# Fifth pass of the routed second layer over 128 rows instead of 64

## What was changed

The stationary operand and the weights of the fifth matmul of each segment's second layer take all 128 partitions instead of partitions 0 to 63. The other 64 partitions hold the low part of the inner values again and the weights' other part, so that this part's product is added. Tiles, buffers and all other instructions stay.

```diff
                          (innerT_hi[0:IA, b, 0, :], weights_of(down_lo[0:IA])),
                          (innerT_hi[:, b, 1, :], weights_of(down_pair)),
                          (innerT_lo[0:IA, b, 0, :], weights_of(down_hi[0:IA])),
-                         (innerT_lo[0:IR, b, 1, :], weights_of(down_pair[0:IR]))]
+                         (innerT_lo[:, b, 1, :], weights_of(down_pair))]
                 for j, (t, w) in enumerate(terms):
```

## What the kernel has to compute

```python
x = x + ffn(cond(x))              # 1024 tokens, width 256
# cond: a 256x256 layer with a rank-16 adapter out of 8, picked by adapter_idx
# ffn, on h = cond(x): a router picks 4 of 16 experts for each token
g = jnp.einsum('nh,ehi->eni', h, w_gate)                        # i = 176
u = jnp.einsum('nh,ehi->eni', h, w_up)
y = jnp.einsum('eni,eih->enh', jax.nn.silu(g) * u, w_down)      # the second layer: contracts 176
routed = jnp.einsum('enh,ne->nh', y, comb)
shared = jax.nn.silu(h @ sh_gate) * (h @ sh_up) @ sh_down       # 704 inner columns
out = routed + jax.nn.sigmoid(h @ sh_gate_w) * shared
```

## The kernel as it stood

| what | value |
|---|---|
| time, median of 3 runs | 239.99 us (237.88 to 240.16) |
| the profiled execution's own time | 242.13 us |
| its span | 240.3 us |
| PE busy | 195.4 us (81%), 1069 matmuls |
| DVE / ACT / POOL busy | 173.4 / 114.5 / 120.8 us |
| L1460, all five forms, x47 each | first starts at 104.3 us, last at 215.0 us |

### Profiler output for the unedited kernel

How to read it: one execution, slowest core, us unless ns; L and a number is a source line. 1 busy time by engine, 2 the same in 40 slices (tenths; PEclk the granted TensorE clock), 3 DMA queues, 4 the chain that set the end, 5 groups by cost and what they waited for, 6 DMA issues and landing times.

```text
span 240.3 us, 4128 instructions
## 1 busy us (share of the span) xinstructions
PE 195.4 (81%) x1069; PEld 158.1 (66%) x1069; DVE 173.4 (72%) x462; ACT 114.5 (48%) x282; POOL 120.8 (50%) x145
## 2 busy tenths in 40 slices
PE   6799999799975925999999998979999999970000
PEld 6687788578754704888887787768788888850000
DVE  0555396968999695689999986647577787750893
ACT  2436998295734406267766654544544444410000
POOL 5003176776982981196767717776554444541000
PEclk9799999999998875699999999999999999995555
DMA  6999999980002311492121103444421211124972
GB/s 161 308 340 338 337 253 229 212 247 0 1 0 76 145 44 45 152 346 72 45 67 46 44 25 109 157 153 132 132 90 65 70 67 61 52 72 147 376 299 89
DMA packets 26142, 33.66 MB, mean 140 GB/s; under 512 B 4536, under 2 KB 21768, under 8 KB 25864
## 3 DMA queue, kind: packets, MB, share of 16 engines
q1 hardware_dynamic: 21568, 24.66, 34.4%
q0 software_dynamic: 3072, 8.39, 10.7%
q10 hardware_dynamic: 1480, 0.34, 0.7%
HBM read 22.91 MB, written 6.29 MB: 122 GB/s over the span
## 4 chain that ended last, share of the span: by engine, by line
PE 24%; DVE 22%; POOL 20%; issue 20%; DMA 6%; ACT 5%; ACTq 1%; SPq 0%; POOLq 0%; DVEq 0%
POOL picks L565 12%; PE acc L1176 6%; POOL rows L556 6%; PE gate_ps L1422 4%; DVE x_sb L1157 4%; PE acc L1460 3%; PE gate_ps L1176 3%; PE up_ps L1176 3%; DMA pick_sb<-picks 3%; DVE tile_hot L970 3%; DMA router_sb<-in_L_ffn_router_w_dram 3%; DVE lane_hot L967 2%; POOL down_lo L572 2%; DVE inner_lo L912 2%; DVE up_ps L905 2%
## 5 line engine op out<-in xcount | busy, mean ns | idle before, releaser
L565 POOL DMA_INDIRECT picks<-y,slot_dest x32 | 31.8, 994 | 34.2 <-DVE y L1124 31.7
L556 POOL DMA_INDIRECT rows<-h_rows,slot_token x32 | 31.8, 994 | 27.1 <-PE up_ps L1392 12.8
L1036 DVE TENSOR_TENSOR hg_lo<-hs,hg_hi 128x256 fp32r<-128x256 f32 x47 | 25.3, 538 | 12.9 <-ACT hg_hi L730 12.2
L1422 PE MATMUL gate_ps<-routed_gu_hi,hg_hi 128*128 x94 | 27.4, 373 | 6.0 <-ACT hg_hi L730 5.5
L786 ACT ACTIVATE r_silu<-gate_ps 128x176 f32<-128x176 f32 x47 | 14.9, 317 | 29.7 <-PE gate_ps L1422 28.1
L1422 PE MATMUL gate_ps<-routed_gu_hi,hg_lo 128*128 x94 | 24.1, 338 | 0.1
L1124 DVE SCALAR_TENSOR_TENSOR y<-acc,weights,y 128x256 f32 x47 | 22.6, 480 | 2.2 <-PE acc L1460 1.3
L524 POOL TENSOR_TENSOR routed_gu_lo<-routed_gu,routed_gu_hi 128x704 fp32r<-128x704 f32 x11 | 18.7, 1707 | 10.7 <-ACT routed_gu_hi L684 10.7
L1422 PE MATMUL gate_ps<-routed_gu_lo,hg_hi 128*128 x94 | 23.0, 327 | 0.0
L709 ACT ACTIVATE hs<-up_ps 128x256 f32<-128x256 f32 x32 | 12.2, 383 | 22.2 <-PE up_ps L1392 22.2
L730 ACT ACTIVATE hg_hi<-hs 128x256 fp32r x47 | 19.3, 412 | 2.8 <-PE gate_ps L1422 1.0
(11 more groups left out here) (204 smaller groups left out, 498.6 us busy)
## 6 DMA issues: line engine op xcount, KB each, us to landing
pick_sb<-picks SPq DMA_DIRECT2D x8, 512.0 KB, 7.6
routed_gu<-in_L_ffn_w_gate_dram SPq DMA_DIRECT2D x8, 352.0 KB, 5.6
routed_gu<-in_L_ffn_w_up_dram SPq DMA_DIRECT2D x8, 352.0 KB, 6.5
down_short<-in_L_ffn_w_down_dram SPq DMA_DIRECT2D x2, 1024.0 KB, 18.3
y<-zeros SPq DMA_DIRECT2D x2, 1024.0 KB, 7.6
down_w<-in_L_ffn_w_down_dram SPq DMA_DIRECT2D x1, 1792.0 KB, 14.5
y<-zeros SPq DMA_DIRECT2D x12, 128.0 KB, 2.0
x_sb<-in_x_dram SPq DMA_DIRECT2D x2, 512.0 KB, 6.0
```

Source lines behind the costliest of these rows:

```text
L556: nc.gpsimd.indirect_dma_start(rows[:, t % ROWS, :], None, h_rows, bass.IndirectOffsetOnAxis(ap=slot_token[:, t:t + 1], axis=0)).then_inc( ...
L565: nc.gpsimd.indirect_dma_start(picks, bass.IndirectOffsetOnAxis(ap=slot_dest[:, t:t + 1], axis=0), y[:, t % RING, :], None).then_inc(sent[ ...
L1036: nc.vector.tensor_tensor(hg_lo[:, v % 2, :, :].rearrange("p k s -> p (k s)"), hs[:, bass.ds(ring[v], 1), :, :].rearrange("p o k s -> p (o ...
L1422: mm = nc.tensor.matmul(rgu_ps[b][:, 0:2 * I], h[:, b, k, :], w[:, bass.ds(expert[v], 1), k, :].rearrange("p o c -> p (o c)"), start=n == ...
```

## On the chip

New time over old: 0.9639, so faster.

| what | before | changed |
|---|---|---|
| time, median | 239.56 us (237.88 to 240.16, 4 runs) | 230.74 us (230.30 to 232.11, 4 runs) |
| ratio, 95% interval | | 0.9639 (0.9588 to 0.9690) |
| the profiled execution's own time / span | 242.13 / 240.3 us | 231.09 / 229.2 us |
| PE busy | 195.4 us | 183.9 us |
| DVE / ACT / POOL busy | 173.4 / 114.5 / 120.8 us | 169.7 / 114.6 / 124.2 us |

The forecast was 234.3 us with a range of 232.3 to 237.3; the kernel is faster than the whole range. The two profiled executions are 11.1 us apart in span, the medians 8.8 us: the profiled one of before, which isn't among the four in the table, lay 2.6 us above their median. So single stretches of the two traces may be compared, but their total overstates the gain.

The account below looks back on a forecast made before the run. TensorE was taken to set the pace late in the segment loop; 5.0 us there plus 0.5 to 1 us around 140 us made about 5.7 us, 239.99 less 5.7 giving 234.3 us, range 232.3 to 237.3.

Parts of the forecast that it names:

- The mechanism: Fifth matmul, late segments: time goes to entering and leaving the 64-row shape, where weight load and matmul don't overlap.
- likelier way to little gain: The gap belongs to waits or the switch to the next weights; time stays near 240 us; within 1%: chance 0.10.
- the saving per segment: Around the fifth matmul of late segments: 0.10 in front plus 0.11 to 0.17 us behind, near 0.25 us.
- the twenty sends at the end: Sends between 171.27 and 214.65 us, all released by TensorE's pace: 20 x 0.25 = 5.0 us saved.
- That VectorE would not bind: Late segments: VectorE waits 7.8 us in 15 times, so it doesn't bind at 1.92 us a segment.
- The early segments: Between 108 and 138 us VectorE is full in every slice, so a faster TensorE waits there.
- the few behind them, around 140 us: Few segments where GpSimd's first send waits for a result: 0.5 to 1 us saved.
- The middle: Before 171.27 us GpSimd's sends and gathers run back to back, 2.56 us apart; a faster TensorE waits there.
- the way to the slower side: Extra active rows lower TensorE's clock over the loop; a tenth costs 4.3 us, giving 244.3 us; slower by over 1%: 0.03.

## Afterwards

### Why the time fell by more than was forecast

The main cause: a matmul that contracts 64 rows, between matmuls of 112 and 128, makes TensorE cross into another shape and back, and each crossing costs 0.19 us. Two crossings a segment made 0.38 us: late segments took 2.17 us with 64 rows and take 1.79 us with 128. Where TensorE sets the pace, in the last twenty of 47 segments, nearly all of this reaches the end. With 128 rows in those segments alone the kernel took 232.93 us against 240.42, 7.5 us less (ratio 0.9636), where the whole change took 8.8 us off (0.9639).

**The mechanism was right.** The forecast said that the gap came from entering and leaving the 64-row shape and not from the columns. With a second 64-row matmul apart from the first, four crossings, a segment took 2.55 us; (2.55 - 1.79) / 4 is 0.19 us, the same as (2.17 - 1.79) / 2. With the two 64-row matmuls next to one another, two crossings, it took 2.16 us. With 96 rows in the fifth matmul it took 1.79 us and the gap was gone, so the gap didn't belong to the waits or to the switch to the next weights, which are the same there; that was the forecast's likelier way to little gain. By the Trainium skill, "TensorEngine Tiling (Array Packing)", section "Key Properties", changing the tiling mode, and not just the tile, drains TensorE. The traces agree in kind and show what it costs here, 0.19 us each way; that a matmul of 64 rows enters such a mode is inferred from these times.

**The step that failed is the saving per segment.** The forecast had "near 0.25 us a segment": 0.10 ahead of the fifth matmul and 0.11 to 0.17 behind it. Measured it is 0.38, in three parts: 0.10 ahead (0.22 to 0.12), 0.19 behind (0.31 to 0.12), and a third part of 0.09 to 0.10 that the forecast didn't count, from the first to the second group of the next segment's matmuls (0.42 us before, 192.84 to 193.26; 0.33 us after, 190.53 to 190.86). The matmul right behind a crossing has its weights loaded under it and not ahead, and so lasts 0.38 instead of 0.28 us. That is true on the way in, where the row of the fifth matmul showed it, and as much on the way out, where it hides in a row that holds two matmuls. For the second part the forecast allowed 0.14 to 0.20 us of spacing to remain, without a reason, though the spacing of undisturbed matmuls, 0.12 us, stood in the same rows. For the twenty sends at the end this makes 43.4 - 36.6 = 6.8 us instead of 5.0. It isn't 20 x 0.38 = 7.6, as the first and the last gaps between these sends hardly shrank (2.93 to 2.87 us, and 1.26 both times).

**That VectorE would not bind held.** It still waited for ScalarE at 1.79 us a segment (2.7 us in 9 waits between 180 and 203 us).

**The early segments gave little, of the size forecast.** The forecast gave them nothing, and 0.5 to 1 us to the few behind them, around 140 us. With 128 rows in the first 18 segments alone the kernel took 239.09 us against 240.42 (ratio 0.9960, 0.9913 to 1.0008): a gain of up to 2.1 us, or none. In the traces the few around 140 us are 2.01 us apart with 128 rows and 2.33 to 2.35 with 64, which makes 1.0 us over three periods. For the segments ahead of them the two traces, put side by side, mislead: they are 2.58 us apart in the one of before and 2.35 us in the one after. In the run with 128 rows in the late segments alone they were 2.35 us apart too, with 64 rows. In that stretch VectorE is busy without a break, and the time of two of its instructions differs: down_pair takes 1.08 us in the trace of before and 0.47 in the one after, hg_lo 0.56 and 0.92 us. Why they differ was not tried, and with one trace for each kernel it isn't shown that executions of one kernel differ in this.

**The middle stayed GpSimd's in the main,** as forecast: its sends there are 2.57 us apart after the change and 2.56 before. They aren't back to back all along, though: the longest gap is 4.00 us before and 2.94 after, and 3.87 us with 128 rows in the late segments alone. It differs from trace to trace, and isn't counted as a gain here.

**What is left open.** 6.8 us at the end and 1.0 us around 140 us make 7.8 of the 8.8 us. The interval on the ratio spans 7.4 to 9.9 us, so the remaining 1.0 us can't be told from the scatter of single executions.

**The clock did not fall,** which was the way to the slower side: PEclk, the granted clock, shows 9 in every slice of the segment loop, before and after.

Why single executions scatter stays open: with 128 rows in the early segments alone they lay between 238.51 and 243.01 us, and one of the slower ones, at 242.07, had the half clock for some 3 us in the middle. That this explains it, or the others, wasn't shown.

### What to carry to other kernels

Where a contraction over 64 rows stands alone between larger ones, filling it up to 96 or 128 rows, here with a product that the split had left out, took no longer than any other matmul here (0.28 us) and saved two crossings (zeros should do as well, which wasn't tried); where it can't be filled, put all 64-row matmuls next to one another. When a switch is priced from a trace, read the spacing until the flow is regular again, one matmul past the exit, and split rows that hold several. A saving on TensorE counts only for the segments in which TensorE sets the pace.

### What the runs showed of the hardware that was not expected

- The cost is by the crossing and not by the matmul: each crossing costs 0.19 us, half of it as a later start (0.21 us behind the matmul ahead instead of 0.12) and half in the first matmul behind it (0.38 instead of 0.28 us), whether that one has 64 rows or 112.
- Without a crossing a weight load runs under the matmul ahead of it although both use all 128 rows (load at 190.41, under the matmul that started at 190.41). The Trainium skill, "TensorE: Matmul & The Clock Gate", section "The mechanism", says in its list that loads overlap with matmuls in flight only for different row groups, and ahead of it that a load into the background weight buffer is pulled ahead too. This trace speaks against the first sentence and agrees with the second.
- With 128 rows in the early segments alone, TensorE waited 1.51 us for gathered rows near 157 us, and the granted clock then was at half for some 3 us. In the kernel before it waited 1.44 us near 159 us and the clock stayed full. What made the difference isn't shown.
